# Causal masks of 32 columns in four array quarters instead of full-width mask matmuls, in an attention and MLP layer

**Profiler page.** One profiled execution on the slowest core, in us unless ns is written; L12 is line 12 of the kernel. 1 busy time (PEld: TensorE's weight loads), 2 busy tenths in 40 slices (PEclk: granted clock), 3 DMA queues, 4 the chain that ended last, 5 costly groups with the idle time before them and its releaser, 6 DMA issues. The chain is left out here.

```text
span 466.9 us, 12179 instructions
## 1 busy us (share of the span) xinstructions
PE 416.6 (89%) x4149; PEld 323.2 (69%) x4149; DVE 357.3 (77%) x888; ACT 297.4 (64%) x535; POOL 160.5 (34%) x299
## 2 busy tenths in 40 slices
PE   2658899999999999999999989767999999999980
PEld 2436677777777777777777766436899888788870
DVE  1327888899889889888888988577566886786776
ACT  1313686787786677768768666645777667667650
POOL 4011332432433333233243341234006347347451
PEclk9957999999999999999999999996999999999995
DMA  6356544544554553454464351000000100110112
GB/s 192 124 157 192 140 118 137 155 135 106 153 153 118 159 137 112 138 148 118 123 165 128 83 148 26 4 2 0 2 0 1 45 18 32 45 45 0 45 46 91
DMA packets 46863, 43.64 MB, mean 93 GB/s; under 512 B 5201, under 2 KB 46569, under 8 KB 46825
## 3 DMA queue, kind: packets, MB, share of 16 engines
q1 hardware_dynamic: 46672, 43.08, 32.3%
q10 hardware_dynamic: 153, 0.07, 0.1%
HBM read 11.21 MB, written 4.19 MB: 33 GB/s over the span
## 5 line engine op out<-in xcount | busy, mean ns | idle before, releaser
L754 DVE TENSOR_REDUCE nmax<-bank 128x4 f32<-128x512 f32 x192 | 130.6, 687 | 36.2 <-PE bank L311 35.2
L545 ACT ACTIVATE p<-bank 128x512 f32<-128x512 f32 x192 | 112.9, 595 | 57.0 <-PE bank L311 53.9
L311 PE MATMUL bank<-k_stk,q_stk 96*128 96x128 bf16 x768 | 76.7, 223 | 1.2 <-DVE nmax L754 1.2
L311 PEld LDWEIGHTS bank<-k_stk,q_stk 96*128 96x128 bf16 x768 | 55.6, 99 | 29.1 <-issue 9.9
L311 PE MATMUL bank<-q_stk,k_stk 99*128 99x128 bf16 x768 | 73.9, 218 | 0.5 <-ACT p L545 0.5
L1076 ACT ACTIVATE h_f<-bank,up_bias 128x512 f32<-128x512 f32 x64 | 44.0, 688 | 38.6 <-PE bank L1039 37.4
L1187 DVE TENSOR_TENSOR h_lo<-h_f,h_hi 128x512 fp32r<-128x512 f32 x64 | 53.0, 836 | 20.2 <-ACT h_hi L1084 20.1
L311 PEld LDWEIGHTS bank<-q_stk,k_stk 99*128 99x128 bf16 x768 | 56.5, 97 | 16.1 <-ACT p L545 0.7
L1049 PE MATMUL bank<-w_q,h_hi 128*128 128x256 f32 x256 | 66.0, 292 | 1.1 <-DVE h_lo L1187 0.9
L1049 PE MATMUL bank<-w_q,h_lo 128*128 128x256 f32 x256 | 63.9, 280 | 0.0
L311 PE MATMUL bank<-mask_qk,ident_bf 128*128 128x512 bf16 x128 | 50.3, 393 | 8.3 <-DMA k_stk<-k_part 7.2
(11 more groups left out here) (142 smaller groups left out, 693.8 us busy)
## 6 DMA issues: line engine op xcount, KB each, us to landing
q_stk<-q_part SPq DMA_DIRECT2D x96, 128.0 KB, 2.4
k_stk<-k_part SPq DMA_DIRECT2D x96, 128.0 KB, 2.4
x_in<-in_L_attn_x_dram SPq DMA_DIRECT2D x16, 256.0 KB, 2.9
xr<-in_L_attn_x_dram SPq DMA_DIRECT2D x16, 256.0 KB, 2.9
out_dram<-y SPq DMA_DIRECT2D x8, 512.0 KB, 2.9
cc<-cc_low SPq DMA_DIRECT2D x32, 64.0 KB, 2.0
w_raw<-in_L_ffn_up_kernel_dram SPq DMA_DIRECT2D x1, 1024.0 KB, 7.9
w_raw<-n_L_ffn_down_kernel_dram SPq DMA_DIRECT2D x1, 1024.0 KB, 8.4
```

The costliest lines, as they stand in the source:

```text
L311: return nc.tensor.matmul(o, lhsT, rhs, start=start, stop=stop, **kw)
L545: nc.scalar.activation(dst, PS2[u % 2][:, :].rearrange("p (h q) -> p h q", h=G), ACT.Exp, scale=SCALE).then_inc(exp_done, 1)
L754: nc.vector.tensor_reduce(nmax[:, u % 3, h0:h0 + G], PS1[u % 2][:, :].rearrange("p (h k) -> p h k", h=G), axis=AX_X, op=ALU.max, negate=Tr ...
```

**Old kernel.**

| | before |
|---|---|
| median of 3 runs | 470.05 us |
| profiled execution, its own time | 468.87 us |
| span of the profile | 466.9 us |
| PE busy | 416.6 us (89%) |
| DVE busy | 357.3 us (77%) |
| ACT busy | 297.4 us (64%) |
| GpSimd busy | 160.5 us (34%) |
| full-width mask matmuls | 128 + 128, 50.3 + 49.0 us busy |
| score matmuls | 768 + 768, 76.7 + 73.9 us busy |
| granted TensorE clock, mean | 0.96 of full |

**Computes.**

```python
c_kv  = x @ Wdkv.T                                  # latent of 64
q     = (x @ Wdq.T @ Wuq.T)                         # 16 heads of 16
k_eff = (Wdq.T @ Wuq.T @ Wuk).reshape(nh, hs, Lkv)
scores = einsum(q, k_eff, c_kv) / sqrt(16)          # 16 batches, 16 heads, 256 x 256
scores = where(tril, scores, finfo.min)             # causal
attn  = softmax(scores)
y     = (attn @ c_kv) @ v_eff                       # per head
x = layernorm(x + y)
# then the MLP, weights quantised to FP4 (E2M1) with power-of-2 scales per block of 32
x = layernorm(x + gelu(x @ dq(up) + up_bias) @ dq(down) + down_bias)
```

**Modification.** The full-width mask matmul of a diagonal block is replaced by four matmuls, each of 32 stationary columns and 4 x 32 moving columns, that write only the 32 x 32 blocks on the diagonal, each in its own quarter of the array. The blocks above the diagonal are masked by seven more contraction rows: thr_q holds -1e38 for queries before a multiple of 32, thr_k holds 1 for keys from that multiple on. These rows are filled once, into all three stacked tiles of q and k. P x V of a head group is cut in two groups of four matmuls (eight pieces in the profile, two for each fp32 matmul), values_first and values_second, and the masks of both passes are issued right behind one of them. For that LEAD is 6, not 4, PV has two banks (the second shared with the side transposes), and the transposes, projections and saves move by a unit or two. Two steps of the quantisation, k = 10 (max and multiply) and k = 13 (clamp), move from DVE to GpSimd. The diff, cut (left out: names of semaphores and tiles, the memsets, the column groups of save_yT, the same two steps taken out of DVE's function, and DVE's rest_part and invert_sum/normalise moved one unit later):

```diff
...
-    ROWS_SET = 13
     MROW = NPROD * D
-    ROWS = MROW + 3
+    NTHR = 7
+    SROW = MROW + NTHR
+    ROWS = SROW + 3
...
-        Q_SLOTS = ((), (1, 2), (3, 4), (5,), (6,), (), (8, 9), (10,), (11,), (), (13,), (15,))
+        Q_SLOTS = ((), (1, 2), (3, 4), (5,), (6,), (), (8, 9), (), (11,), (), (), (15,))
...
-            LEAD = 4
+            LEAD = 6
             PS1, PS2, PROJ = bank[0:2], bank[2:4], bank[4:6]
-            PV, SIDE = bank[6], bank[7]
+            PV, SIDE = bank[6:8], bank[7]
...
-                    def first_scores(b, u):
+                    def diagonal_mask(bank_of, mask):
+
+                        ps = bank_of[:, :].rearrange("p (h k) -> p h k", k=P)
+                        for t in range(P // BLK):
+                            rows = slice(t * BLK, (t + 1) * BLK)
+                            mm(ps[rows, :, rows], ident_bf[:, rows], mask[:, :, rows], stop=False, skip_group_check=True)
+
+                    def first_mask(b, u):
 
                         if u == 0 and b.known == 0:
-
                             pe.wait_ge(rows_set, ROWS_SET)
-                            pe.wait_ge(ones_set, 3 * 16)
-                        if u == 0:
-                            pe.wait_ge(stk_loaded[b.m], (b.round + 1) * (16 * 2 * NPROD))
                         if u >= 2 or b.after(1):
                             pe.wait_ge(max_done, b.n * U + (u - 1))
+                        diagonal_mask(PS1[u % 2], mask_qk)
+
+                    def first_scores(b, u):
+
+                        if u == 0:
+                            if b.known == 0:
+                                pe.wait_ge(thr_set, 6 * 16)
+                            pe.wait_ge(stk_loaded[b.m], (b.round + 1) * (16 * 2 * NPROD))
                         qb, kb, h0, diagonal = unit(u)
+                        if not diagonal:
+                            if u >= 2 or b.after(1):
+                                pe.wait_ge(max_done, b.n * U + (u - 1))
                         ps = PS1[u % 2][:, :].rearrange("p (h k) -> p h k", k=P)
-                        if diagonal:
-                            mm(ps[:], ident_bf[:], mask_qk[:], stop=False, skip_group_check=True)
                         for j in range(G):
...
+                    def second_mask(b, u):
+
+                        if u >= 2 or b.after(1):
+                            pe.wait_ge(exp_done, b.n * U + (u - 1))
+                        diagonal_mask(PS2[u % 2], mask_kq)
+
                     def second_scores(b, u):
 
                         if u == 0:
                             pe.wait_ge(nmax_loaded[b.m], (b.round + 1) * 16)
-                        if u >= 2 or b.after(1):
-                            pe.wait_ge(exp_done, b.n * U + (u - 1))
                         qb, kb, h0, diagonal = unit(u)
+                        if not diagonal:
+                            if u >= 2 or b.after(1):
+                                pe.wait_ge(exp_done, b.n * U + (u - 1))
                         ps = PS2[u % 2][:, :].rearrange("p (h q) -> p h q", q=P)
-                        if diagonal:
-                            mm(ps[:], ident_bf[:], mask_kq[:], stop=False, skip_group_check=True)
...
-                    def values(b, g):
-
-                        pe.wait_ge(exp_done, b.n * U + (3 * g + 3))
+                    def y_cols(g):
+                        return slice((g % 2) * T, (g % 2) * T + T)
+
+                    def values_first(b, g):
+
+                        pe.wait_ge(exp_done, b.n * U + (3 * g + 2))
                         if g == 0:
                             pe.wait_ge(v_saved, b.n + 1)
-                        if g % 2 == 0 and (b.after(1) or g == 2):
-                            pe.wait_ge(yT_saved, b.n * 2 + g // 2)
-                        cols = (g % 2) * T
-                        for j in range(G):
-                            h = G * g + j
-                            mm(PV[BLK * j:BLK * (j + 1), cols:cols + T], v_sb[b.m][:, 0, h, :], p0[:, h, :],
-                               stop=False, skip_group_check=True)
-                        for j in range(G):
-                            h = G * g + j
-                            last = mm(PV[BLK * j:BLK * (j + 1), cols + P:cols + T], v_sb[b.m][:, 1, h, :], p1[:, h, :],
-                                      start=False, skip_group_check=True)
-                        last.then_inc(pv_ready, 1)
-
-                    def y_transposes(b, t):
-
-                        ps = SIDE if t == 0 else PROJ[0]
-                        if t == 0:
-                            pe.wait_ge(yT_saved, (b.n + 1) * 2)
+                            if b.after(1):
+                                pe.wait_ge(yT_saved, b.n * 2 - 1)
+                        if g == 2:
                             if b.known is None or b.known + 1 < NB:
                                 pe.wait_ge(nmT_saved, b.n + 2)
                             else:
                                 pe.wait_ge(yn_done, b.n * TB - 1)
+                        ps = PV[g // 2][:, y_cols(g)]
+                        for j in range(G):
+                            h = G * g + j
+                            mm(ps[BLK * j:BLK * (j + 1), :], v_sb[b.m][:, 0, h, :], p0[:, h, :],
+                               stop=False, skip_group_check=True)
+
+                    def values_second(b, g):
+
+                        pe.wait_ge(exp_done, b.n * U + (3 * g + 3))
+                        ps = PV[g // 2][:, y_cols(g)]
+                        for j in range(G):
+                            h = G * g + j
+                            last = mm(ps[BLK * j:BLK * (j + 1), P:T], v_sb[b.m][:, 1, h, :], p1[:, h, :],
+                                      start=False, skip_group_check=True)
+                        last.then_inc(pv_ready, 1)
+
+                    def y_transposes(b, t):
+
+                        ps = SIDE if t == 0 else PROJ[0]
+                        if t == 0:
+                            pe.wait_ge(yT_saved, (b.n + 1) * 2)
...
+                            second, has_second, v = ((old, has_old, u + U - LEAD) if u < LEAD else
+                                                     (now, has_now, u - LEAD))
+                            diagonal = unit(u)[3]
+                            if u in (0, 3, 6) and has_old:
+                                values_first(old, u // 3 + 1)
+                            if u in (2, 5, 8) and has_old:
+                                values_second(old, u // 3 + 1)
+                            if u == 9 and has_now:
+                                values_first(now, 0)
+                            if u == 11 and has_now:
+                                values_second(now, 0)
+                            if diagonal and has_nxt:
+                                first_mask(nxt, u)
+                            if diagonal and has_second:
+                                second_mask(second, v)
                             if has_nxt:
                                 first_scores(nxt, u)
                             if u == 1 and has_now:
                                 nmax_transposes(now)
-                            if u < LEAD and has_old:
-                                second_scores(old, u + U - LEAD)
-                            if u >= LEAD and has_now:
-                                second_scores(now, u - LEAD)
-                            if u == 0 and has_far:
+                            if has_second:
+                                second_scores(second, v)
+                            if u == 1 and has_far:
                                 projection(far, wq2, 0, PROJ[1], q_ready)
                             if u == 2 and has_far:
                                 projection(far, wk2, 1, PROJ[0], k_ready)
-                            if u == 3 and has_old:
-                                values(old, 2)
                             if u == 4 and has_nxt:
                                 v_product(nxt)
                             if u == 5 and has_farther:
                                 x_transposes(farther)
-                            if u == 6 and has_old:
-                                values(old, 3)
                             if u == 7 and has_farther:
                                 down_projection(farther)
-                            if u == 8 and has_old:
+                            if u == 9 and has_old:
                                 y_transposes(old, 0)
-                            if u == 9 and has_now:
-                                values(now, 0)
                             if u == 10 and has_old:
                                 y_transposes(old, 1)
-                            if u == 11 and has_now:
-                                values(now, 1)
...
-                        act.wait_ge(rows_set, ROWS_SET)
+                        act.wait_ge(thr_made, 2)
                         for t in range(3):
                             act.dma_start(k_stk[t][MROW:ROWS, :, :],
```

(106 more changed lines are left out.)

**Effect.** Change in run time: +7.3%.

The changed kernel takes 505.7 us (median of 4 runs, 499.9 to 510.4) against 470.07 us; the ratio to the kernel before is 1.073, 95% interval 1.065 to 1.080. The profiled execution took 508.4 us, a little over that median. Runs of one kernel scatter with the clock that they are granted; medians are of all runs, and ratios leave out those more than 1.5% over the kernel's fastest.

What follows compares the result with a forecast made beforehand. PE was taken to set the pace in attention, with DVE bunched at batch ends and the feed-forward part unchanged. From 470 us, 16 us saved in batches and 1.5 us added for the drain gave 455.5 us, between 447 and 465.

Steps and rivals of the forecast that it cites:

- 1.1 us saved in each of 14.5 batches: Attention batches: 15.4 us each instead of 16.5 us, some 16 us less over about 14.5 batches.
- a longer drain: End of attention: the second pass, two units further behind, adds about 1.5 us.
- The start: Start of the kernel: longer filling of the threshold rows may cost a little; no size given.
- What PE needs a batch: Attention: PE would need about 15 us a batch with the small masks.
- The estimates for a mask and for the changes of shape: PE in attention: new masks save 1.6 to 2.2 us a batch; four more array-shape changes give back 0.4 us.
- DVE's relief: DVE in attention: moving steps of 478 and 283 ns away cuts about 14.4 to 13.7 us a batch.
- the place where the prediction did expect DVE to be late: Batch ends: last two units and next four hold nearly 9.5 us of DVE work; PE sometimes waits for a maximum.
- The strongest rival named: Attention: masks not side by side, shape changes drain, GpSimd delays DVE; about 478 us; slower by over 1%: 0.06.

**Why the prediction was wrong.**

The prediction was 455.5 us, between 447 and 465, with 6% for slower; measured were 505.7 us, 7% slower than before. Its sum was 1.1 us saved in each of 14.5 batches, less 1.5 us for a longer drain. It had no term for PE's instructions, and none for the time by which the later second pass delays the refill of the stacked tiles.

**The main cause: PE's loop body outgrew what stays with the engine.** Four mask matmuls in place of one are 48 more matmuls a batch, with a weight load each, and a loop body holds three batches. The prediction priced the masks by the columns they stream and never counted instructions. In the trace a trip of PE's loop has about 1,330 instructions before and 1,620 after. In the kernel before no block of PE's instructions is fetched from 172 to 260 us; in the changed kernel nine blocks of 16 KB are, on one trip of 62 us. At each of the two jumps back PE stands still, for 3.93 and 4.28 us. With PE's loop alone written out, the same matmuls in the same order, the kernel took 480.8 us instead of 505.7. This is the larger term: 25 of the 36 us.

Nine blocks are not the size of the body: written out, three batches take six, and three of the nine start within 5.2 us around the jump (234.4, 235.2 and 239.6 us). In the kernel before three batches take five (66 to 116 us). So a body of about five blocks stayed, and one of six or a little more did not. The Trainium skill, "Runtime: NRT & Kernel Launch", section "Instruction fetch mechanics", says that TensorE has 128 KB for instructions, refilled in blocks of 16 KB and ahead of need only in sequence, and that a taken branch to a target outside the current two pages stalls. The trace agrees on the stall in the changed kernel, but not in the kernel before, whose jumps go back over five blocks with no fetch and no pause over 1 us; the 128 KB no run here shows.

The two pauses are 8.2 of the 25 us. Another part came through the DMA engines. In the changed kernel five waits for the stacked tiles between 136 and 261 us are 3.0 to 3.9 us, instead of about 2 us in the written-out kernel. At each of them one instruction block was in flight beside the last transfer of the refill, which took 3.3 to 4.3 us to land; in the written-out kernel, where no block of PE's met it there, it took 2.4 to 2.6 us. Together the five came 7.3 us late. The rest, about 9.5 us by difference, was not measured by itself. The clock bears on it: it was at its lower level for a stretch behind each of these waits, and between 60 and 270 us it is 0.89 of full on average, against 0.95 with PE's loop written out. That the block delays the transfer is read from the traces and was not tried alone; whether one meets it hangs on the timing, since the written-out kernel fetches its blocks too.

**The second cause: the second pass two units later delays the refill of the stacked tiles.** The prediction let this shift cost 1.5 us once, at the drain. But a tile of stacked q and k may be refilled only when the second pass has left it. From there PE had 11.9 to 12.3 us of work left before the next batch in the kernel before (refills that start between 80 and 250 us), and the refill took 9.5 to 11.2 us: it landed 0.7 to 2.8 us ahead of its use. In one such batch of before, the last transfer (usable at 208.76 us) and its first user:

```profile
206.34 0.60 SPq L288 DMA_DIRECT2D k_stk<-k_part  x1
211.52 0.39 PE L311 MATMUL bank<-mask_qk,ident_bf 128*128 128x512 bf16 x1
```

The shift takes two units of 1.4 us from that and the shorter masks about 1 us; 8.3 us are left. In a kernel with three tiles in which all attention loops are written out and the raw weights come in slices (480.9 us), the refill takes 10.0 to 10.8 us and PE waits 2.0 us in every batch. With a fourth tile, all else equal, that wait is gone and the time is 462.6 us, 15 to 18 us less. It takes both the shift and the masks: the shift alone, in the kernel before, gave waits for the refill of 3.6 us in all from 60 to 270 us (and 484.7 us, nearly half of the loss by another wait, for an exponential); the changed kernel with the shift taken back had one of 1.4 us there (and 486.9 us, with the pauses at the jumps).

**The start.** The prediction waved it through as "a little". It is 4.9 us to the first batch's maxima. ScalarE issues six transfers for the threshold rows, from 18.8 to 25.4 us, where three took from 17.8 to 20.7 us, and its first work for q waits behind them, until 25.44 instead of 20.70 us.

**What PE needs a batch was right.** About 15 us were forecast. In the kernel with three tiles and written-out loops PE goes from 183.85 us, the first scores of a batch, to its last masks before the next wait at 198.5 us without a pause: 14.7 us. The estimates for a mask and for the changes of shape together gave 1.2 to 1.8 us saved a batch; the eight pairs at 0.22 instead of 0.44 us save 1.8 us, and cutting P x V cost nothing (0.73 us a head group against 0.79 us).

**DVE's relief was wrong.** 13.7 us of DVE work a batch were forecast, the load before less the two steps of 0.76 us. With a fourth tile and written-out loops, DVE is busy 194.15 of 210 us in batches of 16.15 us, which is 14.9 us a batch, slightly over the 14.6 us of before (182.68 of 210 us at 16.8 us). Two small steps that GpSimd's work now overlaps have become long, one of 184 ns to 729 ns and one of 318 ns to 687 ns. In the kernel before, the first starts at 168.14 us, between two GpSimd operations. In the kernel with four tiles it starts at 152.71 us within one, and ends with it:

```profile
152.25 1.16 POOL L745 TENSOR_TENSOR q_part<-q_r,q_part 128x512 bf16<-128x512 f32 x1 [5.17 <-ACT q_part L639]
```

```profile
152.71 0.73 DVE L898 TENSOR_SCALAR qt_s<-qt_s 128x8 f32<-128x8 f32 x1
```

The moved steps are not what made them long: with both steps (max and multiply, clamp) back on DVE both small ones still took 686 ns, the batch stayed at 16.15 us, and the kernel took 464.6 instead of 462.6 us. That the new order, with the split of q a unit later and the residual sums behind GpSimd's chain, lays them over each other is read from the timelines and was not tried alone. Moving the steps gained nothing in the batches. The Trainium skill, "SBUF — State Buffer", section "SBUF: two separate sides", says that GpSimd and a DVE operation in a mode of two ports, or one with two SBUF inputs against a GpSimd operation that reads SBUF, lock each other out for a whole instruction. The trace agrees for these two: the first ends at 153.44 us, its GpSimd operation at 153.41 us; the second, which has two inputs, at 163.29 us, its GpSimd operation at 163.24 us. Whether the first, with one input, runs in such a mode no run shows.

**So the gain, where it could show, was smaller too.** The forecast was 15.4 us a batch; the best kernel run here, with four tiles and written-out loops, took 16.15 us. PE there waits 1.2 us in every batch for the last piece of the split maxima, close to the place where the prediction did expect DVE to be late.

**The strongest rival named was the wrong one.** It made small masks dear: 0.6 us a pair instead of 0.44 us, 478 us in all. A pair costs 0.22 us. Its sum does not come out either: 0.16 us more for eight pairs in 14.5 batches is 19 us, so about 489 us.

**What to carry to other kernels.**

When one instruction becomes several cheaper ones in a hardware loop, count the instructions of the loop body, and look at the queue that carries instructions: here it was silent within the loop before and busy after, and each jump back then cost a pause of about 4 us, whatever the columns say. When a pass is moved later behind another, list every buffer that it releases, and hold the time from that release to the next use against the length of the refill: here 12 us against 10 us, and two units of 1.4 us with about 1 us of shorter masks were more than the difference. A cure can be cheap: a longer straight run of code and one more buffer together turned 7% slower into 1% faster.

**What was not expected of the hardware.**

- A data transfer takes longer when an instruction block of 16 KB is in flight beside it. In all runs, when a block of PE's started 0.3 to 1.7 us after the issue of a refill's last transfer, that transfer took 3.5 to 4.9 us (11 cases); with no block in flight it took 2.3 to 2.5 us (81 cases).
- From 75 to 300 us, at every pause of PE of 2.9 us or more in the changed kernel the clock went to its lower level, between 1.8 us before the end of the pause and 1.7 us behind it, for 3.4 to 6.9 us. After pauses of 1.7 to 2.5 us it is not settled: in the kernel with three tiles and written-out loops one of twelve came with such a stretch, with PE's loop alone written out four of twelve.
- Masks in four quarters of the array: two groups of four matmuls of 128 columns start 0.06 us apart (162.62 and 162.68 us) and the scores behind them 0.16 us later, together 0.22 us, as long as one matmul of 512 columns takes.
- The tensor_scalar of 128 x 256 (max, multiply) takes 283 ns on DVE and 1067 ns on GpSimd. The clamp takes 401 ns on GpSimd and on DVE 430 ns on average in the kernel before, 283 ns when it was put back in the kernel with four tiles.
